# Convolution stage of a decoder layer: pair products on VectorE, low split on GpSimd, three products per block

## What was changed

The pair products move from GpSimd (three operations on two SBUF operands) to VectorE (two operations, one operand read from PSUM). The low split (kv_lo), until now half on VectorE and half on GpSimd, is one GpSimd operation. The pair groups are laid out in another order, and a block's two banks are one tile, so that a block has three products instead of five. The small operations of the norm use constants in the instruction, and some of their operands lie two elements apart.

```diff
-POOL_LOW = 2
+PAIR_AT = (64, 192, 320, 448, 0)
+Y_AT = 192
...
-        inv_var, eps2, minus_one, minus_half = (sb(nm, [P, 2]) for nm in ("inv_var", "eps2", "minus_one", "minus_half"))
+        inv_pad, var_pad = sb("inv_pad", [P, 2, 2]), sb("var_pad", [P, 2, 2])
+        inv_var, var_eps = inv_pad[:, :, 0], var_pad[:, :, 0]
...
         # GpSimd
                 if split:
                     pool.wait_ge(S["kv_hi_done"], split.n + 1)
-                    pool.tensor_tensor(kv_lo[split.parity][:, 0:POOL_LOW], pairs[split.parity][:, 0:POOL_LOW],
-                                       kv_hi[split.parity][:, 0:POOL_LOW].bitcast(F32),
-                                       ALU.subtract).then_inc(S["kv_lo0_done"], 1)
-                if front:
-                    pool.wait_ge(S["kT_out"], front.n * 2 + 2)
-                    ge(pool, S["kv_lo0_done"], front.n - 1)
-                    ge(pool, S["kv_lo_done"], front.n - 1)
-                    k, p = kT[:], pairs[front.parity][:]
-                    row = [KX, KT]
-                    pool.tensor_tensor(view(p, P, [[PAIR, KT], [1, P]]), view(k, 0, [row, [1, P]]),
-                                       view(k, B, [row, [1, P]]), ALU.mult).then_inc(S["pairs_done"], 1)
-                    pool.tensor_tensor(view(p, 320, [[PAIR, KT], [P, 2], [1, P]]), view(k, 0, [row, [0, 2], [1, P]]),
-                                       view(k, 2 * B, [row, [B, 2], [1, P]]), ALU.mult).then_inc(S["pairs_done"], 1)
-                    pool.tensor_tensor(view(p, 256, [[PAIR, KT], [1, 64]]), view(k, 0, [row, [1, 64]]),
-                                       view(k, 64, [row, [1, 64]]), ALU.mult).then_inc(S["pairs_done"], 1)
+                    pool.tensor_tensor(kv_lo[split.parity][:], pairs[split.parity][:], kv_hi[split.parity][:].bitcast(F32),
+                                       ALU.subtract).then_inc(S["kv_lo_done"], 1)
...
         # VectorE
-                    dve.tensor_tensor(var_eps[:], mean_var[:, :, 1], eps2[:], ALU.add).then_inc(chain, 1)
-                    dve.tensor_tensor(minus_mean[:], mean_var[:, :, 0], minus_one[:], ALU.mult).then_inc(chain, 1)
+                    dve.tensor_scalar(var_eps, mean_var[:, :, 1], EPS, None, ALU.add).then_inc(chain, 1)
+                    dve.tensor_scalar(minus_mean[:], mean_var[:, :, 0], -1.0, None, ALU.mult).then_inc(chain, 1)
+                    dve.tensor_scalar(half_var[:], mean_var[:, :, 1], EPS, -0.5, ALU.add, ALU.mult).then_inc(chain, 1)
                 else:
                     dve.wait_ge(chain, base + 2)
-                    dve.tensor_tensor(half_var[:], var_eps[:], minus_half[:], ALU.mult).then_inc(chain, 1)
-                    dve.reciprocal(inv_var[:], var_eps[:]).then_inc(S["guess_done"], 1)
+                    dve.reciprocal(inv_var, var_eps).then_inc(S["guess_done"], 1)
...
-                for out, y, m in (
-                    (view(t, 0, [[P + B, 2], [1, P]]), view(a, 0, two), view(q, 0, [[0, 2], [1, P]])),
-                    (view(t, 2 * (P + B), [[P + B, 2], [1, P]]), view(b, 0, two), view(q, 0, [[0, 2], [1, P]])),
-                    (view(t, 5 * P, [[1, P]]), view(a, P, [[1, P]]), view(q, B, [[1, P]])),
-                    (view(t, 6 * P, two), view(b, 0, two), view(q, 2 * B, [[B, 2], [1, P]])),
-                    (view(t, 4 * P + 64, [[4 * P - 64, 2], [1, 64]]), view(a, 2 * P, [[0, 2], [1, 64]]), view(q, 0, [[64, 2], [1, 64]])),
+                for out, conv, m in (
+                    (view(t, 0, [[P + B, 4], [1, P]]), view(y, d0, [[P, 4], [1, P]]), view(q, 0, [[0, 4], [1, P]])),
+                    (view(t, 5 * P, [[P, 3], [1, P]]), view(y, d1, [[P, 3], [1, P]]), view(q, B, [[B, 3], [1, P]])),
+                    (view(t, 4 * P + 64, [[4 * P - 64, 2], [1, 64]]), view(y, d4, [[0, 2], [1, 64]]), view(q, 0, [[64, 2], [1, 64]])),
...
+            def make_pairs(h):
+                dve.wait_ge(S["kT_out"], h.n * 2 + 2)
+                dve.wait_ge(S["squares_done"], h.n + 1)
+                ge(dve, S["kv_lo_done"], h.n - 1)
+                k, p, bank = kT[:], pairs[h.parity][:], kT_bank[:]
+                dve.tensor_tensor(view(p, PAIR_AT[1], [[PAIR, KT], [P, 3], [1, P]]), view(bank, 0, [[P, KT], [0, 3], [1, P]]),
+                                  view(k, B, [[KX, KT], [B, 3], [1, P]]), ALU.mult).then_inc(S["pairs_done"], 1)
+                dve.tensor_tensor(view(p, PAIR_AT[4], [[PAIR, KT], [1, 64]]), view(bank, 0, [[P, KT], [1, 64]]),
+                                  view(k, 64, [[KX, KT], [1, 64]]), ALU.mult).then_inc(S["pairs_done"], 1)
...
                 if conv:
                     products(conv, 2)
-                if split:
-                    dve.wait_ge(S["kv_hi_done"], split.n + 1)
-                    dve.tensor_tensor(kv_lo[split.parity][:, POOL_LOW:KT], pairs[split.parity][:, POOL_LOW:KT],
-                                      kv_hi[split.parity][:, POOL_LOW:KT].bitcast(F32),
-                                      ALU.subtract).then_inc(S["kv_lo_done"], 1)
                 if conv:
                     products(conv, 3)
+                if front:
+                    make_pairs(front)
...
         # TensorE
                 if front:
                     pe.wait_ge(S["ctx_loaded"], front.n * 16 + 16)
                     ge(pe, S["squares_done"], front.n)
+                    ge(pe, S["pairs_done"], front.n * 2)
                     turn(kT_bank, ctx_rows, S["ctx_turned"])
```

More of the change, by code:

```diff
@@ L777, in convolution @@
         stats, mean_var = sb("conv_stats", [P, 2, 6]), sb("conv_mean_var", [P, 2, 2])
-        var_eps, rstd, newt = sb("conv_var_eps", [P, 2]), sb("conv_rstd", [P, 2]), sb("conv_newt", [P, 2])
+        rstd, newt = sb("conv_rstd", [P, 2]), sb("conv_newt", [P, 2])
         minus_mean, shift = sb("minus_mean", [P, 2]), sb("shift", [P, 2])
         half_var, three_halves = sb("half_var", [P, 2]), sb("three_halves", [P, 1])
-        inv_var, eps2, minus_one, minus_half = (sb(nm, [P, 2]) for nm in ("inv_var", "eps2", "minus_one", "minus_half"))
-        psum = [ctx.enter_context(nc.psum_tensor(f"conv_bank{i}", [P, 512], F32)) for i in range(8)]
-        y_bank = (psum[0:2], psum[2:4])
-        kT_bank, qT_bank, out_bank, z_bank = psum[4:8]
+        inv_pad, var_pad = sb("inv_pad", [P, 2, 2]), sb("var_pad", [P, 2, 2])
+        inv_var, var_eps = inv_pad[:, :, 0], var_pad[:, :, 0]
+        y_bank = [ctx.enter_context(nc.psum_tensor(f"conv_y{i}", [P, 1024], F32)) for i in range(2)]
+        kT_bank, qT_bank, out_bank, z_bank = (ctx.enter_context(nc.psum_tensor(f"conv_bank{i}", [P, 512], F32)) for i in range(4))
         logit_bank = z_bank
         names = ("zeroed", "terms_zeroed", "const_built", "gate_loaded", "gate_turned", "gate_split", "ctx_loaded", "res_loaded",
-                 "ctx_turned", "kT_out", "mid_normed", "mid_turned", "qT_out", "pairs_done", "squares_done", "kv_hi_done", "kv_lo0_done", "kv_lo_done",
+                 "ctx_turned", "kT_out", "mid_normed", "mid_turned", "qT_out", "pairs_done", "squares_done", "kv_hi_done", "kv_lo_done",
                  "conv_done", "terms_done", "half_summed", "acc_folded", "acc_done", "acc_turned", "out_done", "out_normed",
@@ L850, in body @@
             def body(step):
-                front, split, tail = (step.head(d) for d in (2, 1, -1))
+                split, tail = (step.head(d) for d in (1, -1))
                 if tail:
@@ L886, in newton @@
                 act.wait_ge(S["guess_done"], step.n + 2)
-                act.activation(rstd[:], inv_var[:], ACT.Sqrt).then_inc(S["root_done"], 1)
+                act.activation(rstd[:], inv_var, ACT.Sqrt).then_inc(S["root_done"], 1)
                 act.wait_ge(S["root_done"], step.n + 2)
@@ L909, in body @@
                 if split:
-                    act.wait_ge(S["pairs_done"], split.n * 3 + 3)
+                    act.wait_ge(S["pairs_done"], split.n * 2 + 2)
                     act.wait_ge(S["squares_done"], split.n + 1)
@@ L915, in body @@
                     act.wait_ge(S["ctx_turned"], front.n + 1)
-                    ge(act, S["pairs_done"], front.n * 3)
+                    ge(act, S["pairs_done"], front.n * 2)
                     src = kT_bank[:].rearrange("p (k t) -> p k t", k=KT)
@@ L919, in body @@
                     act.activation(kT[:, :, P:KX], src[:, :, 0:64], ACT.Copy).then_inc(S["kT_out"], 1)
-                    ge(act, S["kv_lo0_done"], front.n - 1)
                     ge(act, S["kv_lo_done"], front.n - 1)
-                    act.activation(pairs[front.parity][:, :, 0:P], src, ACT.Square).then_inc(S["squares_done"], 1)
+                    at = PAIR_AT[0]
+                    act.activation(pairs[front.parity][:, :, at:at + P], src, ACT.Square).then_inc(S["squares_done"], 1)
                 if split or out:
@@ L962, in _ @@
             dve.memset(three_halves[:], 1.5).then_inc(S["norm_cleared"], 1)
-            for const, value in ((eps2, EPS), (minus_one, -1.0), (minus_half, -0.5)):
```

(36 more changed lines are left out.)

## The computation

```python
def _L0_xattn_ref(k, v, q, ssm_kernel, D, head_dim):     # k = v = ctx, q = layernorm(x)
    kv = jnp.einsum('bhil,bhjl->bijhl', k_, v_)          # 8 x 8 products of channels in each of 32 heads
    kv_f = jnp.fft.rfft(kv, n=fft_size)
    kernel_f = jnp.fft.rfft(ssm_kernel, n=fft_size)
    y = jnp.fft.irfft(kv_f * kernel_f, n=fft_size)[..., :L]      # causal convolution along L = 512
    out = y + kv * D[None, None, None, :, None]
    out = jnp.einsum('bijhl,bhil->bjhl', out, q_)
    ...

x = x + _L0_attn_ref(_layernorm(x, axis=-1), ...)
x = x + _L0_xattn_ref(ctx_2048, ctx_2048, _layernorm(x, axis=-1), L0_xattn_ssm_kernel, L0_xattn_D, 8)
x = x + _L0_ffn_ref(_layernorm(x, axis=-1), ...)
```

## The kernel as it stood

| | before |
|---|---|
| median of 3 runs | 2866.52 us (2862.31 to 2869.63) |
| the profiled execution's own time | 2859.64 us |
| its span | 2857.9 us |
| granted TensorE clock, mean of the span | 0.968 of full |
| granted clock, 1100 to 1200 us | 1.00 |
| one step of the convolution (from the start of one fold, L1026, at 1098.70 us to the next at 1114.29 us) | 15.59 us |
| TensorE busy, 900 to 1350 us | 386.24 of 450 us |
| VectorE busy, 900 to 1350 us | 447.97 of 450 us |
| GpSimd busy, 900 to 1350 us | 419.87 of 450 us |
| ScalarE busy, 900 to 1350 us | 244.66 of 450 us |

### Its profile

The page is one execution under the profiler, slowest core; times in us unless marked ns, Lnnn a source line. Parts: engine busy times, 40 slices in busy tenths (PEclk is TensorE's granted clock), DMA queues, the critical chain, the costliest instruction groups (busy, mean ns, idle before and its releaser), DMA issues.

```text
span 2857.9 us, 44532 instructions
## 1 busy us (share of the span) xinstructions
PE 2650.8 (93%) x14984; PEld 2305.6 (81%) x14984; DVE 1437.0 (50%) x2819; ACT 1153.2 (40%) x2829; POOL 835.2 (29%) x770
## 2 busy tenths in 40 slices
PE   6999999999996888888699999999999999999998
PEld 5888888888885777777588787887878878788787
DVE  5777877778765999999632121121221221112111
ACT  4666666666654555555342222222222222222222
POOL 2433333233316999999200000000280000000000
PEclk8999999999987999999799999999999999999999
DMA  6464655646443454444441111011230111001100
GB/s 136 76 103 87 98 96 88 106 79 98 86 68 93 120 146 128 138 136 126 156 143 59 60 59 54 7 59 60 80 121 22 60 60 59 30 31 59 60 15 15
DMA packets 129964, 234.02 MB, mean 82 GB/s; under 512 B 12312, under 2 KB 20792, under 8 KB 129824
## 3 DMA queue, kind: packets, MB, share of 16 engines
q1 hardware_dynamic: 125104, 223.12, 32.5%
q0 software_dynamic: 2560, 8.39, 0.9%
q10 hardware_dynamic: 2160, 0.53, 0.1%
HBM read 131.18 MB, written 50.50 MB: 64 GB/s over the span
## 4 chain that ended last, share of the span: by engine, by line
PE 49%; issue 1%; DMA 0%; DVE 0%; ACT 0%; SPq 0%; DVEq 0%; ACTq 0%
PE moe_bank L746 16%; PE moe_bank L745 16%; PE moe_bank L747 16%; DMA w_stage<-in_w 0%; DVE w_lo L1391 0%; SPq L1258 0%; SPq L1262 0%; DVE x_rows L1422 0%; ACT w_hi L1321 0%; DVE h_lo L1405 0%; SPq L1250 0%; ACT hid L1335 0%; ACT h_hi L1339 0%; DVE tile_sum L1354 0%; ACT w_hi L1322 0%
## 5 line engine op out<-in xcount | busy, mean ns | idle before, releaser
L1405 DVE TENSOR_TENSOR h_lo<-hid,h_hi 128x512 fp32r<-128x512 f32 x256 | 183.3, 716 | 1112.4 <-ACT h_hi L1339 1112.4
L1335 ACT ACTIVATE hid<-moe_bank,b_cols 128x512 f32<-128x512 f32 x256 | 176.7, 690 | 1058.2 <-PE moe_bank L747 1058.2
L746 PE MATMUL moe_bank<-z_lo,w_hi 128*128 128x512 f32 x1024 | 405.2, 396 | 14.7 <-issue 14.7
L745 PE MATMUL moe_bank<-z_hi,w_hi 128*128 128x512 f32 x1024 | 404.2, 395 | 9.0 <-issue 6.3
L747 PE MATMUL moe_bank<-z_hi,w_lo 128*128 128x512 f32 x1024 | 403.5, 394 | 0.0
L745 PE MATMUL moe_bank<-w_hi,h_hi 128*128 128x512 f32 x1024 | 398.5, 389 | 0.6 <-DVE h_lo L1405 0.6
L746 PE MATMUL moe_bank<-w_lo,h_hi 128*128 128x512 f32 x1024 | 398.3, 389 | 0.0
L747 PE MATMUL moe_bank<-w_hi,h_lo 128*128 128x512 f32 x1024 | 398.3, 389 | 0.0
L745 PE MATMUL conv_bank<-kv_hi,taps_hi 128*128 128x320 f32 (+1 forms) x640 | 202.9, 317 | 45.1 <-DVE terms L1015 21.8
L746 PEld LDWEIGHTS moe_bank<-z_lo,w_hi 128*128 128x128 f32 x1024 | 195.6, 191 | 57.8 <-issue 16.9
L745 PEld LDWEIGHTS moe_bank<-z_hi,w_hi 128*128 128x128 f32 x1024 | 195.4, 191 | 52.8 <-issue 12.1
(11 more groups left out here) (188 smaller groups left out, 5716.3 us busy)
## 6 DMA issues: line engine op xcount, KB each, us to landing
q_stack<-r_hi SPq DMA_DIRECT2D x64, 256.0 KB, 5.6
k_stack<-r_hi SPq DMA_DIRECT2D x64, 256.0 KB, 5.9
z_hi<-zT_d SPq DMA_DIRECT2D x16, 1024.0 KB, 7.6
z_lo<-zT_d SPq DMA_DIRECT2D x16, 1024.0 KB, 9.4
x_rows<-x_d SPq DMA_DIRECT2D x16, 1024.0 KB, 8.4
x_in<-in_x SPq DMA_DIRECT2D x16, 512.0 KB, 4.5
q_stack<-r_lo SPq DMA_DIRECT2D x32, 256.0 KB, 7.0
k_stack<-r_lo SPq DMA_DIRECT2D x32, 256.0 KB, 7.2
```

What stands on the lines that cost most here:

```text
L745: pe.matmul(out, lhs[0], rhs[0], start=first, stop=False)
L746: pe.matmul(out, lhs[0], rhs[1], start=False, stop=False)
L1335: act.activation(hid[:, j % 2, :], h_bank[j % 4][:], ACT.Gelu_apprx_tanh, bias=b1_cols[:, e, j:j + 1]).then_inc(h_bank_free, 1)
L1405: dve.tensor_tensor(h_lo[:, j % 2, :], hid[:, j % 2, :], h_hi[:, j % 2, :].bitcast(F32), ALU.subtract).then_inc(h_low, 1)
```

## Measured

Slower: a run takes 2.8% more time than it did.

| | before | after |
|---|---|---|
| median, this comparison | 2868.07 us (4 runs) | 2949.66 us (4 runs, 2937.84 to 2960.26) |
| ratio of the times | 1 | 1.0285, 95% interval 1.0241 to 1.0328 |
| span of the profiled execution | 2857.9 us | 2936.1 us |
| first fold to last fold of the 32 heads | 910.3 to 1386.6 us | 907.9 to 1475.0 us |
| the same, mean of the 31 intervals | 15.36 us | 18.29 us |

The change makes the kernel slower by 2.85%. The start of the convolution stage hardly moves (its first fold starts 2.4 us earlier); all of the loss arises inside the stage: the last fold starts 88.4 us later. The span grows by 78.2 us only, because the experts stage, whose code is the same, took 10 us less in this profiled execution. Why is not shown.

What follows compares the result with a forecast made beforehand. The loop through VectorE and GpSimd, not VectorE's own work, was to set the convolution step at 14.9 us: 0.65 us less, 20 us over the stage, plus 2 us from shorter pipeline filling, giving 2844 us, range 2814 to 2858.

Steps and rivals of the forecast that it cites:

- That the small operations don't wait for GpSimd: Convolution stage, VectorE: only operations on two contiguous SBUF operands wait for GpSimd, so half_var loses its wait, 1.05 us.
- That a VectorE operation waits for the end of the running GpSimd operation: Convolution stage: a VectorE operation on two contiguous SBUF operands ends only after the running GpSimd operation has.
- That the fold would take the wait over, with a step of 14.9 us: Convolution stage: the fold, issued inside GpSimd's 5.3 us split, waits for its end; step 14.9 us for 15.59.
- that sum: Convolution step: product 1.4, additions 5.27, split 5.3, first fold 1.1, second about 0.55, next product 1.26: 14.9 us.
- The other side, that the small operations sit behind the whole split: Convolution stage: small strided operations still wait for GpSimd; step about 16.3 us, time 2888 us; slower had chance 0.08.
- The savings in VectorE's own work: Convolution step: products 0.5 us less, half_var's wait 1.05 less, low split (2.04) out, pair products (about 2.0) in: 14.0 us.

## Afterwards

### Why the prediction was wrong

The main cause of the loss: GpSimd's low split is now one operation of 5.1 us, and a two-element VectorE operation (variance plus epsilon) is issued 0.44 us after it starts and stands still until it ends: it is 4.68 us long, and takes 0.15 where nothing holds it. It stands in front of the product of block 1, which frees the PSUM banks of the convolution's block 3, so TensorE stands still for 2.97 us and then runs block 3 mostly at the lower clock, 5.5 us for 3.4. The steady step grew from 15.6 us to 18.8. With the split put only behind those small operations, all else as changed, the step was 15.8 us and the kernel took 2856.6 us instead of 2949.7; with the split cut into four operations, 2829.5.

**That the small operations don't wait for GpSimd: wrong, and this is the step that failed.** The prediction held that only operations on two contiguous SBUF operands wait, so that with operands two elements apart the small ones were free. It named no row of a small operation with operands apart. The one of the kernel before that seems to bear it out is the same variance operation: 0.15 us long, with one operand apart, while GpSimd was adding. Here is that row and the next, from VectorE's timeline of the kernel before:

```profile
1111.42 0.15 DVE L988 TENSOR_TENSOR conv_var_eps<-conv_mean_var,eps 128x2 f32<-128x2 f32 x1
1111.49 0.16 DVE L989 TENSOR_TENSOR minus_mean<-conv_mean_var,minus_one 128x2 f32<-128x2 f32 x1
```

and the third and fourth of GpSimd's additions in the same step, which a merged row of four additions hides:

```profile
1110.24 1.28 POOL L858 TENSOR_TENSOR terms<-terms 128x512 f32<-128x512 f32 x1
1111.60 1.30 POOL L858 TENSOR_TENSOR terms<-terms 128x512 f32<-128x512 f32 x1
```

The third addition ends (1111.52) and the fourth starts (1111.60) just while the two small operations run. They had hit the gap. The next one (half_var, minus half of the variance), issued at 1111.68, came 0.08 us after the fourth had started and took 1.23 us. With the small operations in the form on two tensors and one operand apart, in the changed kernel, the variance operation took 4.66 us (2957.0 us in all); with that operation alone in that form, 4.66 us as well (2943.3 us, one run). Neither form, with operands two elements apart, was spared the wait. The Trainium skill, page "SBUF — State Buffer", section "Who interferes with whom", says that a VectorE instruction with two SBUF inputs contends with a GpSimd one that reads SBUF, that operations with a constant can contend as well in their two-port mode, and that the one issued second blocks until the first has finished. The traces agree: both forms took 4.7 us, while a product out of PSUM, started 0.17 us after the split, took its usual 1.35 us (with the split behind the small operations, at 1114.94).

**That a VectorE operation waits for the end of the running GpSimd operation: right.** With the split in quarters the variance operation ended with the first quarter, not with the last: it took 0.96 us instead of 4.68, and the next small operation that waited took 1.38.

**That the fold would take the wait over, with a step of 14.9 us: right only where the small operations don't take it.** In the kernel as changed the first fold (the first of VectorE's two additions) took 1.22 us, without a wait, since the split was over. With the split put behind the small operations, the fold took 4.77 us and the steady step was 15.8 us, not 14.9; 0.98 us of each step is GpSimd's new wait ahead of the split, which that sum didn't have. No run has the split whole, the small operations free and no such wait, so the 14.9 us for that case weren't measured.

**The other side, that the small operations sit behind the whole split: right in kind, too small.** The prediction named this way to a loss with 16.3 us a step and 2888 us, and gave a slower kernel a chance of 8%. The steady step measured 18.8 us and the time 2950. The term left out is TensorE. The sum went along VectorE and GpSimd alone, from the last product of one head to that of the next, and took for granted that block 3 would be ready. In the profile after, the loop in the step shown, one of the longer ones, is: product of the last block 1.44 us, four additions 5.22, split 5.10, rest of the small operations 0.61, product of block 1 to TensorE's start 1.41, block 3 at the low clock until the next last product 5.76; together 19.54 us, the distance of the last products at 1102.92 and 1122.46. At full clock block 3 would be about 2.1 us shorter (3.4 for 5.5), which leaves an estimated 17.4. So both the wait for block 3 and its clock were missing.

**The savings in VectorE's own work: right.** A block's three products take 1.27 us from start to start for 1.38 with five, the pair products 2.0 us. What was saved became time in which VectorE waits for TensorE, 2.69 us before the last product of the step shown.

**The clock: not foreseen.** The kernel before kept 1.00 in this stage. The clock of the changed kernel falls while block 2 runs (its matmuls lengthen at 1111.5), before TensorE's long wait at 1113.7, and comes back at about 1121.7. The fall itself is therefore not put down to that wait: with the split behind the small operations TensorE waits at most 0.4 us for such a product, and the clock was still 0.92, and 0.53 from 1114.90 to 1118.50 us, in blocks 2 and 3. Which part of the new order brings the fall wasn't tried and stays open. That the low level lasted through block 3 in the changed kernel (0.54 there; over 100 us 0.86, against 0.92 without the wait) goes with the wait.

### What to carry to other kernels

When VectorE and GpSimd both read SBUF operands, list each engine's operations by issue time and ask which VectorE operation will be issued inside which GpSimd operation; size does not protect it, a two-element operation took 4.7 us instead of 0.15. Keep GpSimd's operations short there (four of 1.4 us instead of one of 5.1 brought 4% here), or fix by a semaphore which VectorE operation meets the long one, and let it be one that no other engine waits for. A short duration beside a merged row is no evidence that an operation is exempt: look at the single operations, and at whether it fell into a gap.

### What the runs showed of the hardware that was not expected

- A gap of 0.08 us between two GpSimd operations is enough for small VectorE operations to pass, and that happens at the same place in every step: in the 26 steps from 950 to 1350 us of the kernel before, the variance operation took 148 to 155 ns each time, and half_var 1209 to 1240 ns each time. In the kernel before with the small operations alone changed, all three passed in all 26 steps (156 to 167 ns); the gap there was 0.07 us in the step shown.
- The wait goes both ways: the quarter of the split that met the first fold took 2.44 us instead of 1.41.
- Taking the wait of 1.1 us away from half_var in the kernel before was worth nothing (ratio 0.9996): the fold behind it took 3.23 us on average for 2.32.
- The experts stage, with the same code in all kernels, took 1426 us from its first to its last matmul of the first kind in the profile before and 1416 in the one after. The other kernel with the old convolution has 1434, the four others with the new one 1415 to 1419. Whether the stage ahead has a part in this wasn't tried. So a difference of 10 us between single profiles need not arise in the stage that was changed.
